# Graph layers with residual norm: ScalarE's square of the third group moved behind p_hi 7, and GpSimd's h_lo of two pairs in group 0 held behind VectorE's m_lo

## The chip, the cores and the metric

One core of one Trainium2 chip runs the kernel. The metric is the device time of one execution in microseconds (us); lower is better. Three runs of the kernel before took 514.84, 516.37 and 516.96 us, so the median is 516.37 us.

## The reference

Input x holds 128 graphs of 64 nodes with 512 features. Two layers follow each other, each with a residual and a layer norm:

```python
W = adj * adj
x = layernorm(x + einsum('bnf,nm->bmf', x, W) + bias)

z_l, z_g, v = h @ W_lang.T, h @ W_grav.T, h @ W_V.T        # h is x here
A_l = relu(zn_l @ zn_l.T) * not_eye                         # zn_l: rows of z_l over their norm
A_g = exp(-d2(z_g) / (2 sigma^2)) * not_eye
K   = w_l * rownorm(A_l * mask) + (1 - w_l) * rownorm(A_g * mask)
x = layernorm(x + (K @ v) @ W_O.T)
```

The kernel never forms z_l and z_g. It takes G = W.T W once for each side, keeps a triangular factor of it in blocks ("l_lang", "l_grav"), forms p = L h for each group, and gets h G h.T (the "gram") from p and h. W_V and W_O are multiplied into one matrix m ahead of the groups. Each fp32 operand of the large products is split into an fp16 high part and an fp16 low part (x_hi and x_lo, h_hi and h_lo, p_hi and p_lo, m_hi and m_lo), and three products of the parts replace one fp32 product.

## The kernel before

The 128 graphs are worked in 16 groups of 8 graphs (512 rows); a group is held as 4 pairs of 128 rows by 512 features. Each engine has its own instruction list, written out by hand; semaphores tie them together. `opening` is group 0, `iteration` a group after it, and the loop of L445 runs groups 1 to 12 two at a time; groups 13, 14 and 15 stand behind the loop. While TensorE works on group g, the other engines close group g-1 ("before"), form h of group g+1 ("nxt"), scale and split x of group g+2 ("split") and square x of group g+3 ("third"), whose sum of squares gives the scale of the fp16 split. Group 12 is the last that has a third, so a square of a third group stands in 12 iterations beside the opening.

TensorE (L705 to L756), for a group: the mixing product of x of the next group into the front banks (mix, L478), p of the lang side (project, L527, and diagonal_blocks, L539), mix again, p of the grav side, the attention product of the group before (attend, L677), values 0 (L575), the gram (L597), values 1 to 3, and a small product for the norm of x of the third group. The gram waits for all eight p_hi and all eight p_lo (L582, L583). Values 0 of the opening needs m_lo (L570). The last pass of project with j = 2 waits for ht_turn (L513).

ScalarE in an iteration (L958 to L1006): among other work p_hi of unit 4, the square of the third group's pair 0 (x_squares, L812 to L817, which waits for the load of x_in at L813), p_hi 5 to 7 (p_high, L833), squares 1 to 3, h_hi 2, x scaled, h_hi 3 and the copy of the gram. p_hi 5 needs TensorE's first release of the grav side's diagonal blocks, p_hi 6 and 7 the second (L551, L559).

VectorE in the opening (L1294 to L1338): p_lo 0 to 2, m_lo 0 and 1, y of pair n = 2, p_lo 3, m_lo 2 and 3, y of pair n = 3, row statistics, p_lo 4, row statistics, moments, p_lo 5 to 7, then the norm of the rows of pairs n = 2 and 3. m_lo (L1239 to L1242) reads m_f32 and m_hi, both in SBUF:

```python
dve.scalar_tensor_tensor(out=m_lo[:, k, :], in0=m_f32[:, k, :], scalar=up[:, 2:3],
                         in1=m_hi[:, k, :], op0=ALU.mult, op1=ALU.subtract).then_inc(wt_lo, 1)
```

wt_lo is raised once by each of the two low parts of l and once by each of the four m_lo, so it stands at 2 + DC = 6 when all m_lo are done.

VectorE in an iteration around the change (L1378 to L1388): p_lo 4, the residual of the group before's pair 0, p_lo 5 to 7, the norm of rows 2.

GpSimd in the opening (L1593 to L1613): ln1 of the next group's first half, x_scale, x_back, h_lo 0 and 1 (h_low, L1538, each behind its h_hi), ln1 of the second half (behind VectorE's moments), h_lo 2 and 3, t_diagonal and the rest.

SyncE issues all transfers in order (L422 to L430). For group 1 (L366 to L373): the transposes of h_hi and h_lo of pairs 0 and 2, then the copy of y into h (keep_rows, L380, behind all four h), the transposes of pairs 1 and 3, then the four copies into ht_turn (turn, L395 to L397), then the load of x_in of group 4 (L349). A transpose of an h_lo waits for GpSimd (L371).

Of the kernel before, what the change touches and what calls it, by code (L numbers as in the profile page):

```python
# [58 lines left out]
def resnorm_graph_kernel(nc, x, adj, bias, w_lang, w_grav, w_v, w_o, gate, log_sigma, out):  # L59
    B, N, D = x.shape  # L60
    DC = D // P
# [18 lines left out]
    with ctx:  # L80
# [6 lines left out]
        def sem(name):  # L87
            return ctx.enter_context(nc.semaphore(name))
# [152 lines left out]
        wt_lo = sem("wt_lo")  # L241
# [76 lines left out]
        def by_batch(tile):  # L318
            return tile[:, :].rearrange("p (b n) -> p b n", b=GB)
# [491 lines left out]
        def _(act):  # L811
            def x_squares(g, p, first=False):  # L812
                act.wait_ge(x_loaded[g.parity], g.half * 32 + 32)  # L813
                if p == 0 and not first:
                    act.wait_ge(xsum_ready, g.prev().count(1, 0))
                act.activation(x_square[:, p, :], x_in[g.parity][:, p, :], ACT.Square,  # L816
                               accum_out=xssq[:, p:p + 1]).then_inc(xssq_ready, 1)  # L817

            def x_scaled(g, p):
                act.wait_ge(xscale_ready, g.prev().count(1, 1))  # L820
                act.activation(x_in[g.parity][:, p, :], x_in[g.parity][:, p, :], ACT.Copy,  # L821
                               scale=xscale[g.parity][:, 0:1]).then_inc(xscaled_ready, 1)

            def x_high(g, p):
                act.wait_ge(l0_done, g.prev().count(2, p // 2 + 1))
                act.wait_ge(xscaled_ready, g.prev().count(4, p + 1))
                act.activation(x_hi[:, p, :], x_in[g.parity][:, p, :], ACT.Copy).then_inc(xhi_ready, 1)  # L827

            def h_high(g, n, rows=y):
                act.wait_ge(h_ready, g.count(4, n + 1))  # L830
                act.activation(h_hi[:, MIXED[n], :], rows[:, MIXED[n], :], ACT.Copy).then_inc(hhi_ready, 1)  # L831

            def p_high(g, j, first):  # L833
                if j == 0 and not first:
                    act.wait_ge(gram_done, g.prev().count(1, 1))
                act.wait_ge(proj_done, g.count(12, j + 1))
                act.activation(p_hi[:, j % 4, :, j // 4, :], by_batch(unit_bank[j]),  # L837
                               ACT.Copy).then_inc(phi_ready, 1)
# [29 lines left out]
            def kt_high(g):  # L868
                act.wait_ge(kt_done, g.count(1, 1))
                act.activation(kt_hi[:, :, :], ps_v[:, 0:PAIRS * N].rearrange("p (a n) -> p a n", a=PAIRS),  # L870
                               ACT.Copy).then_inc(kthi_ready, 1)
# [41 lines left out]
            def opening(g, nxt, split, third):  # L913
                for p in range(PAIRS):
                    x_squares(split, p)
                m_high(0)
                p_high(g, 0, True)
                p_high(g, 1, True)
                p_high(g, 2, True)
                m_high(1)  # L920
                p_high(g, 3, True)
                h_high(nxt, 0)
                h_high(nxt, 1)
                for p in range(PAIRS):
                    x_scaled(split, p)
                for j in range(4, 8):
                    p_high(g, j, True)
                x_squares(third, 0)
                x_squares(third, 1)
                x_squares(third, 2)  # L930
                h_high(nxt, 2)
                h_high(nxt, 3)
                x_squares(third, 3)
                x_high(split, 0)
                t_copy(g, True)
                x_high(split, 1)
                x_high(split, 2)
                u_high(g, 0, opening_value_bank)
                keep_blocks(g)
                u_high(g, 1)  # L940
                swap_blocks(g)
                x_high(split, 3)
                u_high(g, 2)
                u_high(g, 3)
                exponent(g)

            def iteration(g, has_prev, has_next, has_split, has_square):
                before = g.prev()
                nxt = g.next() if has_next else None
                split = nxt.next() if has_split else None  # L950
                third = split.next() if has_square else None
                if not has_prev:
                    opening(g, nxt, split, third)
                    return
                if has_split:
                    x_scaled(split, 0)
                    x_high(split, 0)
                p_high(g, 0, False)  # L958
                p_high(g, 1, False)
                if has_split:  # L960
                    x_scaled(split, 1)
                p_high(g, 2, False)
                if has_split:
                    x_scaled(split, 2)
                p_high(g, 3, False)
                if has_split:
                    x_high(split, 1)
                if has_next:
                    h_high(nxt, 0)
                    h_high(nxt, 1)  # L970
                kt_high(before)
                if has_split:
                    x_high(split, 2)
                p_high(g, 4, False)
                if has_square:
                    x_squares(third, 0)
                p_high(g, 5, False)
                p_high(g, 6, False)
                p_high(g, 7, False)
                if has_next:  # L980
                    if has_square:
                        x_squares(third, 1)
                        x_squares(third, 2)
                        x_squares(third, 3)
                    h_high(nxt, 2)
                    if has_split:
                        x_scaled(split, 3)
                    h_high(nxt, 3)
                    t_copy(g, False)
                    u_high(g, 0)  # L990
                    o_squares(before, 0)
                    o_squares(before, 1)
                    u_high(g, 1)
                    keep_blocks(g)
                    swap_blocks(g)
                    u_high(g, 2)
                    o_squares(before, 2)
                    o_squares(before, 3)
                    u_high(g, 3)
                    exponent(g)  # L1000
                    if has_split:
                        x_high(split, 3)
                    normalise(before, 0)
                    normalise(before, 1)
                    normalise(before, 2)
                    normalise(before, 3)  # L1006
                else:
                    t_copy(g, False)
                    o_squares(before, 0)
                    o_squares(before, 1)  # L1010
                    u_high(g, 0)
                    exponent(g)
                    o_squares(before, 2)
                    o_squares(before, 3)
                    u_high(g, 1)
                    u_high(g, 2)
# [504 lines left out]
        def _(pool):  # L1521
# [4 lines left out]
            def x_back(g):  # L1526
                pool.wait_ge(xscale_ready, g.prev().count(1, 1))
                pool.tensor_tensor(xback[:, :], xscale[g.parity][:, :], wscale[:, :], ALU.mult).then_inc(xback_ready, 1)
# [9 lines left out]
            def h_low(g, n, rows=y):  # L1538
                pool.wait_ge(hhi_ready, g.count(4, n + 1))
                pool.tensor_tensor(h_lo[:, MIXED[n], :], rows[:, MIXED[n], :], h_hi[:, MIXED[n], :],  # L1540
                                   ALU.subtract).then_inc(hlo_ready, 1)
# [51 lines left out]
            def opening(g, nxt, split, third):  # L1593
                pool.wait_ge(norm_copied, 3)
                pool.tensor_tensor(rnorm[:, 2:3], ssq_all[:, 2:3], minus_half[:, 2:3], ALU.pow).then_inc(norm_pow, 1)
                ln1(nxt, 0)
                x_scale(split)
                x_back(split)
                h_low(nxt, 0)
                h_low(nxt, 1)  # L1600
                ln1(nxt, 1)
                h_low(nxt, 2)
                h_low(nxt, 3)
                t_diagonal(g)
                x_low(split, 0)
                inverse_norm(g)
                norm_factors(g, True)
                x_low(split, 1)
                x_scale(third)
                x_back(third)  # L1610
                pool.wait_ge(s_ready, g.count(1, 1))
                x_low(split, 2)
                x_low(split, 3)  # L1613
# [85 lines left out]
```

## Time and profile before

| what | value |
|---|---|
| median of three runs | 516.37 us |
| profiled execution | 517.51 us |
| its span, first to last instruction | 515.7 us |
| around the span | 1.81 us |
| TensorE busy | 502.5 us (97%) |
| VectorE busy | 425.8 us (83%) |
| ScalarE busy | 408.2 us (79%) |
| GpSimd busy | 256.5 us (50%) |
| granted TensorE clock, mean | 0.996 |

Times of rows are microseconds from the span's start. Overlapping instructions of one engine (TensorE's are pipelined) are counted once in busy time. An engine's idle time is shown in brackets at the instruction that ended it, with what released it.

### The profile page before, as it was taken

The numbers are of one execution on the slowest core, as the hardware profiler recorded it, in microseconds if no ns is written. First come the engines' busy times: TensorE is split into PE (matmuls) and PEld (weight loads), VectorE is DVE, ScalarE is ACT, GpSimd is POOL, SyncE is SP. The second block draws the span as 40 slices with busy tenths as digits, with TensorE's granted clock in tenths as the row PEclk, the third lists the DMA queues.
The fourth block names the chain that finished last, engine by engine and source line by source line (L and its number), as shares of the span: only waits on it lengthen the run. The fifth ranks groups of instructions, "written<-read, shape, count | busy, mean of one in ns | idle before, by whom it ended". The sixth has DMA issues, their size and how long they took to land.

```text
span 515.7 us, 15646 instructions
## 1 busy us (share of the span) xinstructions
PE 502.5 (97%) x5858; PEld 268.9 (52%) x5858; DVE 425.8 (83%) x1006; ACT 408.2 (79%) x844; POOL 256.5 (50%) x344
## 2 busy tenths in 40 slices
PE   9999899999999999999999999999999999999993
PEld 7544454645464544646464645546464645545461
DVE  1667879797898989798998989798988989797585
ACT  0668867878989898989889898889889886947536
POOL 1336365655474655555464655654564746435021
PEclk9999999999999999999999999999999999999998
DMA  8996275593766758574756658675757563646304
GB/s 221 307 155 152 65 176 99 154 196 79 244 117 205 145 168 203 167 189 129 204 105 215 136 174 188 173 193 143 200 106 222 117 202 78 168 124 140 117 3 163
DMA packets 99884, 81.77 MB, mean 159 GB/s; under 512 B 72976, under 2 KB 77328, under 8 KB 97936
## 3 DMA queue, kind: packets, MB, share of 16 engines
q1 hardware_dynamic: 99856, 81.39, 62.7%
q8 instruction: 18, 0.29, 0.2%
q14 instruction: 10, 0.08, 0.1%
HBM read 21.27 MB, written 16.78 MB: 74 GB/s over the span
## 4 chain that ended last, share of the span: by engine, by line
PE 84%; DMA 5%; DVE 4%; SPq 3%; ACT 2%; issue 1%; POOL 1%; POOLq 0%; ACTq 0%; DVEq 0%
PE proj L575 23%; PE proj L527 17%; PE ps_t L597 8%; PE ps_k L575 7%; PE proj L539 6%; PE ps_k L527 6%; DMA x_in<-in_x 5%; PE front L478 4%; PE ps_k L539 4%; PE ps_t L539 2%; PE ps_t L677 2%; PE front L677 2%; PE proj L798 1%; PE ps_v L641 1%; DVE p_lo L1125 1%
## 5 line engine op out<-in xcount | busy, mean ns | idle before, releaser
L1535 POOL TENSOR_TENSOR x_lo<-x_in,x_hi 128x512 f16<-128x512 f32 x60 | 71.1, 1188 | 51.5 <-DVE ks_sb L1209 38.2
L1540 POOL TENSOR_TENSOR h_lo<-y,h_hi 128x512 f16<-128x512 f32 x60 | 69.6, 1180 | 48.5 <-ACT h_hi L831 48.5
L575 PE MATMUL proj<-m_hi,ht_hi 128*64 128x512 f16 x384 | 73.9, 379 | 0.0
L575 PE MATMUL proj<-m_hi,ht_lo 128*64 128x512 f16 x384 | 73.8, 379 | 0.0
L575 PE MATMUL proj<-m_lo,ht_hi 128*64 128x512 f16 x384 | 73.8, 379 | 0.0
L539 PE MATMUL proj<-ht_turn,l_turn 64*64 64x512 f16 x432 | 68.1, 379 | 0.0
L837 ACT ACTIVATE p_hi<-proj 128x512 f16<-128x512 f32 x96 | 51.5, 594 | 18.1 <-PE proj L539 18.1
L1125 DVE TENSOR_TENSOR p_lo<-proj,p_hi 128x512 f16<-128x512 f32 x96 | 60.1, 681 | 4.0 <-ACT p_hi L837 3.7
L597 PE MATMUL ps_t<-p_hi,ht_hi 128*64 128x128 f16 x512 | 43.9, 219 | 3.0 <-DVE p_lo L1125 2.8
L890 ACT ACTIVATE o<-o,nmr,rstd 128x512 f32<-128x512 f32 x60 | 43.9, 803 | 2.4 <-POOL nmr L1561 1.7
L597 PE MATMUL ps_t<-p_lo,ht_hi 128*64 128x128 f16 x512 | 43.8, 219 | 0.0
L597 PE MATMUL ps_t<-p_hi,ht_lo 128*64 128x128 f16 x512 | 43.8, 219 | 0.0
L1078 DVE SCALAR_TENSOR_TENSOR y<-front,xinv,bias_b 128x512 f32<-128x512 f32 x60 | 43.2, 741 | 0.6 <-DMA h<-y 0.4
L885 ACT ACTIVATE o_square<-o,omean 128x512 bf16<-128x512 f32 x60 | 42.7, 717 | 0.4
L821 ACT ACTIVATE x_in<-x_in,xscale 128x512 f32<-128x512 f32 x60 | 42.8, 719 | 0.0
L816 ACT ACTIVATE x_square<-x_in 128x512 bf16<-128x512 f32 x60 | 37.3, 632 | 6.9 <-DMA x_in<-in_x 6.9
L1097 DVE BATCH_NORM_STATS2 stats<-y 128x6 f32<-128x512 f32 x64 | 42.1, 679 | 0.0
L831 ACT ACTIVATE h_hi<-y 128x512 f16<-128x512 f32 x60 | 36.1, 634 | 6.7 <-DVE y L1110 6.6
L827 ACT ACTIVATE x_hi<-x_in 128x512 f16<-128x512 f32 x60 | 37.6, 628 | 0.9
L527 PE MATMUL proj<-ht_hi,l_lang_hi 128*128 128x512 f16 x96 | 36.6, 381 | 0.0
L527 PE MATMUL proj<-ht_hi,l_lang_lo 128*128 128x512 f16 x96 | 36.4, 379 | 0.0
L527 PE MATMUL proj<-ht_lo,l_lang_hi 128*128 128x512 f16 x96 | 36.4, 379 | 0.0
(286 smaller groups left out, 1562.7 us busy)
## 6 DMA issues: line engine op xcount, KB each, us to landing
x_in<-in_x SPq DMA_DIRECT2D x32, 512.0 KB, 7.8
h<-y SPq DMA_DIRECT2D x15, 1024.0 KB, 5.1
out<-o SPq DMA_DIRECT2D x15, 1024.0 KB, 5.3
ht_turn<-ht_hi SPq DMA_DIRECT2D x16, 192.0 KB, 5.0
ht_turn<-ht_lo SPq DMA_DIRECT2D x16, 192.0 KB, 3.3
ht_turn<-ht_hi SPq DMA_DIRECT2D x16, 128.0 KB, 5.0
ht_turn<-ht_lo SPq DMA_DIRECT2D x16, 128.0 KB, 4.1
w_raw_lang<-in_L_gnn_W_lang SPq DMA_DIRECT2D x4, 256.0 KB, 3.5
```

What stands on the lines that cost most here:

```text
L527: pe.matmul(unit_bank[j][:, :], a[s][:, blk(k, c), :], b[g.parity][:, k, :], start=(n == 0), stop=False, skip_group_check=True)
L539: return pe.matmul(unit_bank[4 * side + c][cols, :], w, x, start=start, stop=True, skip_group_check=True)
L575: mm = pe.matmul(at[q * N:(q + 1) * N, :], a[g.parity][:, k, rows:rows + N], b[:, k, :], start=(n == 0), stop=(n == len(passes) - 1))
L597: mm = pe.matmul(ps_t[q * N:(q + 1) * N, p * P:(p + 1) * P], t[g.parity][:, c, b * N:(b + 1) * N], a[:, c, b, :, :].rearrange("p s n -> p ...
L821: act.activation(x_in[g.parity][:, p, :], x_in[g.parity][:, p, :], ACT.Copy, scale=xscale[g.parity][:, 0:1]).then_inc(xscaled_ready, 1)
L837: act.activation(p_hi[:, j % 4, :, j // 4, :], by_batch(unit_bank[j]), ACT.Copy).then_inc(phi_ready, 1)
L885: act.activation(o_square[:, p, :], o[:, p, :], ACT.Square, scale=D ** -0.5, bias=omean[:, p:p + 1], accum_out=ovar[:, p:p + 1]).then_inc( ...
L890: act.activation(o[:, p, :], o[:, p, :], ACT.Identity, scale=rstd2[:, p:p + 1], bias=nmr2[:, p:p + 1]).then_inc(out_ready, 1)
L1078: dve.scalar_tensor_tensor(out=y[:, MIXED[p], :], in0=front[p % 2][:, :], scalar=xinv[g.parity][:, 0:1], in1=bias_b[:, :], op0=ALU.mult, o ...
L1125: dve.tensor_tensor(p_lo[:, j % 4, :, j // 4, :], by_batch(unit_bank[j]), p_hi[:, j % 4, :, j // 4, :], ALU.subtract).then_inc(plo_ready, 1)
L1535: pool.tensor_tensor(x_lo[:, p, :], x_in[g.parity][:, p, :], x_hi[:, p, :], ALU.subtract).then_inc(xlo_ready, 1)
L1540: pool.tensor_tensor(h_lo[:, MIXED[n], :], rows[:, MIXED[n], :], h_hi[:, MIXED[n], :], ALU.subtract).then_inc(hlo_ready, 1)
```

## The change

ScalarE's first square of the third group goes from between p_hi 4 and p_hi 5 to behind p_hi 7, where the other three squares stand; this holds in the 12 iterations that have a third group. In the opening, GpSimd waits for all four m_lo before h_lo 0 and 1 of group 1.

```diff
@@ -971,14 +971,11 @@
                 kt_high(before)
                 if has_split:
                     x_high(split, 2)
-                p_high(g, 4, False)
-                if has_square:
-                    x_squares(third, 0)
-                p_high(g, 5, False)
-                p_high(g, 6, False)
-                p_high(g, 7, False)
+                for j in range(4, 8):
+                    p_high(g, j, False)
                 if has_next:
                     if has_square:
+                        x_squares(third, 0)
                         x_squares(third, 1)
                         x_squares(third, 2)
                         x_squares(third, 3)
@@ -1596,6 +1593,7 @@
                 ln1(nxt, 0)
                 x_scale(split)
                 x_back(split)
+                pool.wait_ge(wt_lo, 2 + DC)
                 h_low(nxt, 0)
                 h_low(nxt, 1)
                 ln1(nxt, 1)
```

## Rows read from the trace of the kernel before

**Rows 1.** The page: busy us (share of the span) x instructions

```profile
PE 502.5 (97%) x5858; PEld 268.9 (52%) x5858; DVE 425.8 (83%) x1006; ACT 408.2 (79%) x844; POOL 256.5 (50%) x344
```

**Rows 2.** TensorE's waits: engine line <- releaser: us, times, longest

```profile
PE ps_t L597 <- DVE p_lo L1125: 2.8, 2, 1.8
```

**Rows 3.** Windows: length, busy us of PE, PEld, DVE, ACT, POOL, clock, DMA, GB/s

```profile
131.00:160.00 29.00, 29.00 (x366) 15.44 (x368) 25.49 (x61) 25.35 (x54) 16.25 (x22) 1.00 0.69 178
```

**Rows 4.** Timeline of TensorE, opening and start of group 1: start, us, what

```profile
59.31 0.38 PE L575 MATMUL ps_v<-m_lo,ht_hi 128*64 128x512 f16 x2
59.52 0.38 PE L575 MATMUL ps_v<-m_hi,ht_lo 128*64 128x512 f16 x2
61.74 0.25 PE L597 MATMUL ps_t<-p_hi,ht_hi 128*64 128x128 f16 x2 [1.83 <-DVE p_lo L1125]
...
77.25 0.38 PE L527 MATMUL proj<-ht_hi,l_lang_lo 128*128 128x512 f16 x1
```

**Rows 5.** Timeline of VectorE, opening

```profile
53.60 0.74 DVE L1078 SCALAR_TENSOR_TENSOR y<-front,xinv,bias_b 128x512 f32<-128x512 f32 x1
...
54.85 2.17 DVE L1241 SCALAR_TENSOR_TENSOR m_lo<-m_f,up,m_hi 128x512 f16<-128x512 f32 x2
...
58.21 0.67 DVE L1125 TENSOR_TENSOR p_lo<-ps_k,p_hi 128x512 f16<-128x512 f32 x1
...
59.74 1.85 DVE L1125 TENSOR_TENSOR p_lo<-proj,p_hi 128x512 f16<-128x512 f32 x3
```

**Rows 6.** Instructions of m_lo and of the row statistics: shortest/median/longest ns

```profile
L1241 DVE SCALAR_TENSOR_TENSOR m_lo<-m_f,up,m_hi x4: 739/742/1509, 52.3 to 56.3; 128x512 f16<-128x512 f32 x4
...
L1097 DVE BATCH_NORM_STATS2 stats<-y x64: 673/680/685, 17.5 to 459.8; 128x6 f32<-128x512 f32 x64
```

**Rows 7.** Timeline of GpSimd, opening

```profile
53.35 2.46 POOL L1540 TENSOR_TENSOR h_lo<-y,h_hi 128x512 f16<-128x512 f32 x2 [1.89 <-ACT h_hi L831]
59.90 0.19 POOL L1546 TENSOR_TENSOR ve<-mv,eps_ln 128x2 f32<-128x2 f32 x1 [4.08 <-DVE mv L1104]
```

**Rows 8.** Timeline of ScalarE, opening

```profile
56.60 0.60 ACT L837 ACTIVATE p_hi<-ps_k 128x512 f16<-128x512 f32 x1 [0.37 <-PE proj L539]
```

**Rows 9.** Timeline of SyncE's queue: transfers of group 1

```profile
57.27 1.27 SPq L372 DMA_TRANSPOSE ht_lo<-h_lo  x1
62.53 0.52 SPq L380 DMA_DIRECT2D h<-y  x1
63.10 3.28 SPq L372 DMA_TRANSPOSE ht_hi<-h_hi  x1
...
73.56 0.62 SPq L397 DMA_DIRECT2D ht_turn<-ht_lo  x1
```

**Rows 10.** DMA issues between 60 and 78 us: KB, us to landing

```profile
ht_turn<-ht_lo SPq DMA_DIRECT2D x1, 128.0 KB, 2.6
```

**Rows 11.** Timeline of ScalarE, group 2

```profile
114.87 0.60 ACT L837 ACTIVATE p_hi<-ps_k 128x512 f16<-128x512 f32 x1 [0.53 <-PE proj L539]
117.06 0.63 ACT L816 ACTIVATE x_square<-x_in 128x512 bf16<-128x512 f32 x1 [1.59 <-DMA x_in<-in_x]
...
117.69 1.55 ACT L837 ACTIVATE p_hi<-proj 128x512 f16<-128x512 f32 x3
```

**Rows 12.** Timeline of VectorE, group 2

```profile
116.17 0.75 DVE L1217 SCALAR_TENSOR_TENSOR o<-ps_t,ku_scale,h 128x512 f32<-128x512 f32 x1
...
118.30 1.89 DVE L1125 TENSOR_TENSOR p_lo<-proj,p_hi 128x512 f16<-128x512 f32 x3 [1.37 <-ACT p_hi L837]
```

**Rows 13.** Timeline of TensorE, group 2

```profile
115.09 0.38 PE L539 MATMUL proj<-ht_lo,l_grav_hi 64*64 64x512 f16 x1
...
119.09 0.38 PE L575 MATMUL ps_k<-m_hi,ht_lo 128*64 128x512 f16 x2
120.42 0.25 PE L597 MATMUL ps_t<-p_hi,ht_hi 128*64 128x128 f16 x2 [0.95 <-DVE p_lo L1125]
```

**Rows 14.** Squares L816 from 130 to 420 us: ScalarE idle until: us, times

```profile
  DMA x_in<-in_x: 2.9, 10
```

## The prediction

> **What bounds the kernel now.** I read four views, in this order. The page first: TensorE is busy in 97% of the span, the next engine in 83% [rows 1]. So a change in another engine's order is worth only what it gives back of TensorE's idle time. Then TensorE's waits: only p_lo makes it wait for long at the gram, twice in the whole execution, 2.8 us together [rows 2]. The timeline puts one of the two in the opening, at 61.74 us [rows 4], and the other in group 2, at 120.42 us [rows 13]. Last a window of one group's length behind the second wait: TensorE is busy in 29.00 of 29.00 us [rows 3]. From group 3 on TensorE is the bound, with no hole that the order of squares could fill. The reader is to take from this that the change has two places at most where it can pay, and that each is a chain of p_lo that ends late.
>
> **Part one, the opening.** VectorE has one unbroken chain here: m_lo 2 and 3, y, statistics, p_lo 4, statistics, moments, p_lo 5 to 7. The last three p_lo start at 59.74 and end at 61.59 [rows 5]; TensorE's gram starts 0.15 us later [rows 4]. TensorE's last value product before it started at 59.52, the one ahead of it at 59.31, so they follow each other every 0.21 to 0.22 us and the gram could have started at 59.74. The slack that VectorE may recover is 61.74 - 59.74 = 2.00 us.
>
> In that chain one m_lo took 1509 ns where the median is 742 [rows 6]. It is the third: the third and fourth together took 2.17 us from 54.85 [rows 5]. Over the same time GpSimd ran its two h_lo, from 53.35 to 55.81, and no h_lo lay beside the fourth [rows 7]. Both instructions read two SBUF tensors. I take the excess, 1509 - 742 = 767 ns, as the price of h_lo lying beside m_lo. The added wait takes it out, since both h_lo then start behind the fourth m_lo: gain 0.77 us.
>
> The Trainium skill, page "SBUF — State Buffer", section "Who interferes with whom", has a rule for this pair: a VectorE instruction with two SBUF inputs and a GpSimd instruction that reads SBUF exclude each other, and the one that comes second is blocked to the end of the first. By that rule m_lo would be late by 55.81 - 54.85 = 0.96 us, which would make the first term 0.96; the trace has 0.77, and the sum goes by the trace.
>
> What the wait delays. It is queued ahead of everything on GpSimd, so h_lo 0 starts at about 57.02 - 0.77 = 56.25 instead of 53.35 [rows 5, 7], 2.9 us later. Two h_lo took 2.46 us, so they end at 58.71. Behind them stands ln1, which waits for VectorE's moments until 59.90 now [rows 7] and until 59.13 then: 0.4 us to spare, cost nothing. If that cover were gone, each further delay of h_lo would move the norm of rows 2 and 3, but not p_lo 7, which stands ahead of it.
>
> VectorE's work beside h_lo in its new place is y, statistics, p_lo 4 and statistics again. None reads two large SBUF tensors. A y of the same kind ran at 53.60 beside h_lo in 0.74 us [rows 5], and the longest of all 64 statistics took 685 ns against a median of 680 [rows 6], though in every group some of them lie beside GpSimd's work. So I price new contention at nothing. The other end of this unknown is one instruction stretched as m_lo was, 0.77 us, and then the opening gains nothing.
>
> ScalarE's supply holds: p_hi 4 ends at 57.20 [rows 8], and p_lo 4 would start at 58.21 - 0.77 = 57.44 [rows 5].
>
> SyncE's queue. Three of its transposes are moved: that of h_lo 0, of the next h_hi behind it in the queue, and of h_lo 1. The last of them was issued at 57.27 and took 1.27 [rows 9]. Now the first can go at 56.25 + 2.46/2 = 57.48, and three of 1.27 end at 61.29. Next stands the copy of y into h, at 62.53 now [rows 9], where it waited for VectorE, and at 61.76 then. So the queue is free 0.47 us before it is wanted. The last copy into ht_turn was issued at 73.56 and landed 2.6 us later [rows 9, 10], at 76.16; TensorE's pass that needs it started at 77.25 [rows 4]. That is 1.09 us of cover, and both ends move by the same 0.77. Sum of part one: -0.77 us, bounds 0 and -0.96.
>
> **Part two, the square.** The instruction itself is kept in all 12 iterations: 0.63 us before, 0.63 us after. What changes is who stands behind its wait for the load of x_in. In group 2 ScalarE was idle 1.59 us for that load, started the square at 117.06 and the three p_hi only at 117.69 [rows 11]. VectorE was idle 1.37 us for them, and its three p_lo ran from 118.30 to 120.19 [rows 12].
>
> After the change p_hi 5 follows p_hi 4 at about 115.4. TensorE's second release came from a product that started at 115.09 and took 0.38 [rows 13], so p_hi 6 at about 115.9 has no wait. All three take 1.55 us [rows 11] and end near 116.9. VectorE's residual ends at 116.17 + 0.75 = 116.92 [rows 12]; then three p_lo of 1.89 end at 118.81. With the 0.15 us from p_lo to product that the opening showed, the gram could start at 118.96. TensorE's own stream frees it at 119.09 + 0.22 = 119.31 [rows 13]. So the wait goes whole: 120.42 - 119.31 = 1.11 us. That is more than the 0.95 us of idle because the last product's drain is counted as busy.
>
> What is late next in group 2: the squares. The first still waits for its load, until 117.06, then four of about 0.62 end near 119.5, where they ended near 121 before. h_hi 2 behind them needs the norm of rows 2, which is VectorE's next instruction behind p_lo 7 at 118.81. Both come over a microsecond earlier than now, so nothing there reaches TensorE.
>
> In the ten iterations from group 3 on the loads keep ScalarE waiting 2.9 us together, 0.29 us each [rows 14]. TensorE does not feel it now [rows 3], so the change gives nothing there. Group 1 had no such wait. The cover for this zero is that p_lo 7 is early for the gram; the move only makes it earlier. Sum of part two: -1.11 us; bounds 0, if the load's lateness is particular to this execution, and -1.11, since TensorE's own stream allows no more.
>
> **The sum.** -0.77 - 1.11 = -1.88 us. The profiled execution took 517.51 us and would take 515.63. It stands 1.14 us above the median; taken from the median, 516.37 - 1.88 = 514.49, or 514.5 us, 0.36% less.
>
> **The rivals.** (a) Only the opening pays: the late load in group 2 was an accident of the profiled execution, and the timed runs rarely have it. For it: the ten loads behind are late by 0.29 us only, and this one by 1.59. Against it: it is the first group whose load is queued behind a store, and the runs shown differ by only 2.1 us. Time: 516.37 - 0.77 = 515.6.
>
> (b) Only group 2 pays: the long m_lo has another cause, or the two h_lo stretch something else on VectorE. For it: one case of a long m_lo is thin evidence, and the y, statistics and p_lo right behind m_lo now run beside h_lo. Against it: the overlap in time is exact, and nothing in the new place has the same form. In this case the change does not do what it says. Time: 516.37 - 1.11 = 515.3.
>
> (c) Slower: SyncE's queue becomes the bound at the start of group 1. The three moved transposes now end close to the copy of y. One transpose that was issued while that copy was moving took 3.28 us instead of 1.27 [rows 9]. If all three took 3.28, the queue would be free at 57.48 + 9.84 = 67.32, 5.56 behind 61.76. The cover of 1.09 us goes first, and TensorE waits 4.47 in the project of group 1; less the 1.88 gained, that is +2.6 us, 519.0. TensorE begins to lose once the three stretch by 0.47 + 1.09 = 1.56 together, and the kernel becomes slower than before beyond 3.44. Against it: at their new time nothing else is in flight, and the one at 57.27 took 1.27.
>
> (d) More is unlocked, since ScalarE has 0.29 us more slack in each of ten groups: if a third of it reached TensorE, ten times 0.1 us and the 1.88 would give 513.5. Against it, the full windows [rows 3].
>
> **How the numbers follow.** A measurement of this kernel can tell about 0.5%, 2.6 us, from no change; the bounds are 513.8 and 519.0. Chances: forecast 0.60, (a) 0.15, (b) 0.10, (c) 0.05, (d) 0.10. The range reaches over (a), (b) and (d) and takes in that two medians of runs that spread over 2.1 us differ by some 0.7 us by themselves: 513.3 to 516.6. Faster by over 0.5% is (d) and a share of the forecast that the spread carries there: 0.14. Slower by over 0.5% is half of (c): 0.03. The rest, 0.83, is within 0.5%.
>
> **What would show it.** Right: all four m_lo near 742 ns; h_lo 0 of group 1 starting just behind the fourth; the gram of the opening 0.77 us earlier, TensorE's wait there 1.83 - 0.77 = 1.06 us; no wait for p_lo at the gram of group 2; ScalarE's wait for x_in still there but ahead of four squares, and gone from group 3 on, since the three p_hi ahead of it take 1.55 us. Wrong: a stretched y or p_lo beside the new h_lo, the copy of y later than 61.8, or a wait of TensorE for ht_turn or for h's transposes in group 1.

## The result and the profile after

The changed kernel took 514.19 us in the median of 19 runs (512.97 to 517.33); the kernel before, on the same chips, 516.55 us (514.84 to 520.45). The ratio is 0.9956 with a 95% interval of 0.9935 to 0.9976, so the kernel is faster by 0.2 to 0.65%. The profiled execution took 515.49 us with a span of 513.7, 2.0 us less than the span before.

The page of the kernel after has TensorE at 98%, and the view of its waits has lost one of the two for p_lo and gained a small one for a transfer (us in total, times, longest):

```profile
PE 502.2 (98%) x5858; PEld 268.9 (52%) x5858; DVE 424.4 (83%) x1006; ACT 407.5 (79%) x844; POOL 258.0 (50%) x344
```

```profile
PE ps_t L597 <- DVE p_lo L1122: 1.1, 1, 1.1
...
PE proj L527 <- DMA ht_turn<-ht_lo: 0.2, 1, 0.2
```

In the opening, the view of one tile's instructions (count, then shortest/median/longest ns) has the four m_lo alike, where [rows 6] had one of 1509 ns:

```profile
L1238 DVE SCALAR_TENSOR_TENSOR m_lo<-m_f,up,m_hi x4: 742/744/747, 52.0 to 55.3; 128x512 f16<-128x512 f32 x4
```

The timelines of VectorE, GpSimd and SyncE's queue after, answering to [rows 5, 7, 9]:

```profile
54.61 1.41 DVE L1238 SCALAR_TENSOR_TENSOR m_lo<-m_f,up,m_hi 128x512 f16<-128x512 f32 x2
55.93 0.75 DVE L1075 SCALAR_TENSOR_TENSOR y<-front,xinv,bias_b 128x512 f32<-128x512 f32 x1
...
58.73 1.86 DVE L1122 TENSOR_TENSOR p_lo<-proj,p_hi 128x512 f16<-128x512 f32 x3
```

```profile
56.10 2.29 POOL L1537 TENSOR_TENSOR h_lo<-y,h_hi 128x512 f16<-128x512 f32 x2 [4.89 <-DVE m_lo L1238]
58.89 0.19 POOL L1543 TENSOR_TENSOR ve<-mv,eps_ln 128x2 f32<-128x2 f32 x1 [0.51 <-DVE mv L1101]
```

```profile
57.29 1.20 SPq L372 DMA_TRANSPOSE ht_lo<-h_lo  x1
58.53 1.27 SPq L372 DMA_TRANSPOSE ht_hi<-h_hi  x1
59.84 1.26 SPq L372 DMA_TRANSPOSE ht_lo<-h_lo  x1
61.53 0.52 SPq L380 DMA_DIRECT2D h<-y  x1
```

The pair of m_lo is down from 2.17 to 1.41 us. h_lo starts behind it, ends at 58.39 and still leaves GpSimd 0.51 us idle before ln1. The last moved transpose ends at 61.10, 0.43 us ahead of the copy of y.

In group 2 the timelines of ScalarE, VectorE and TensorE after answer to [rows 11 to 13]:

```profile
114.04 0.60 ACT L837 ACTIVATE p_hi<-ps_k 128x512 f16<-128x512 f32 x1 [0.53 <-PE proj L539]
114.53 1.57 ACT L837 ACTIVATE p_hi<-proj 128x512 f16<-128x512 f32 x3
116.01 0.63 ACT L816 ACTIVATE x_square<-x_in 128x512 bf16<-128x512 f32 x1
```

```profile
116.01 1.88 DVE L1122 TENSOR_TENSOR p_lo<-proj,p_hi 128x512 f16<-128x512 f32 x3
```

```profile
104.72 0.38 PE L527 MATMUL proj<-ht_lo,l_lang_hi 128*128 128x512 f16 x1
105.26 0.39 PE L527 MATMUL proj<-ht_hi,l_lang_lo 128*128 128x512 f16 x1 [0.15 <-DMA ht_turn<-ht_lo]
...
118.26 0.38 PE L575 MATMUL ps_k<-m_hi,ht_lo 128*64 128x512 f16 x2
118.47 0.22 PE L597 MATMUL ps_t<-p_hi,ht_hi 128*64 128x128 f16 x2
```

The gram follows the last value product by 0.21 us, without a wait. The new wait for ht_turn is at 105.26, 0.54 us behind the product ahead of it. Before, the same two products were 0.36 us apart, where 0.22 is usual:

```profile
105.73 0.38 PE L527 MATMUL proj<-ht_lo,l_lang_hi 128*128 128x512 f16 x1
106.09 0.39 PE L527 MATMUL proj<-ht_hi,l_lang_lo 128*128 128x512 f16 x1
```

To compare executions I cut each at marks of TensorE: the first L527 product of group 0 ("start"), and the first gram product of groups 0 to 3. The table holds the differences of those rows' starts, the last column the span less the mark of gram 3. Each row is one execution, the profiled one; e4, e5, e6, e9 and e12 were executed only once and are compared by these stages alone.

| run | start | to gram 0 | to gram 1 | to gram 2 | to gram 3 | rest |
|---|---|---|---|---|---|---|
| before | 43.99 | 17.75 | 28.72 | 29.96 | 28.73 | 366.55 |
| after | 43.75 | 16.98 | 28.72 | 29.02 | 28.70 | 366.53 |
| e1_wait_only | 42.88 | 16.97 | 28.84 | 29.94 | 28.93 | 366.44 |
| e2_square_only | 42.93 | 17.74 | 28.72 | 28.78 | 28.70 | 366.73 |
| e3_load_first | 41.83 | 17.74 | 28.72 | 28.79 | 28.70 | 366.52 |
| e4_wait5 | 42.67 | 16.98 | 28.72 | 29.98 | 29.38 | 366.47 |
| e5_memset | 42.89 | 16.98 | 28.72 | 29.88 | 28.72 | 366.81 |
| e6_copy | 42.00 | 16.98 | 28.72 | 29.76 | 28.72 | 366.72 |
| e7_mlo_pool | 45.48 | 16.80 | 30.41 | 28.73 | 28.70 | 366.68 |
| e8_after_again | 43.60 | 16.98 | 28.72 | 28.83 | 28.70 | 366.47 |
| e9_copy4 | 42.02 | 17.54 | 28.72 | 29.89 | 28.72 | 366.51 |
| e10_after_load_first | 41.67 | 16.98 | 28.72 | 29.67 | 28.70 | 366.46 |
| e11_mlo3_pool | 42.80 | 16.79 | 28.95 | 29.88 | 28.93 | 366.55 |
| e12_before_again | 43.82 | 17.75 | 28.72 | 29.98 | 28.72 | 366.51 |

From before to after the 2.0 us are 0.24 ahead of group 0, where the change does nothing, 0.77 in the opening, 0.94 between grams 1 and 2, and 0.05 behind.

### The profile page after: what moved, and what is told of

It reads as the page before. It is cut to its first block, busy times and chain, and to the rows that moved or that the text cites. A ratio compares the mean times of both kernels' runs of the same rounds, so it can differ in the third digit from the quotient of the medians.

```text
span 513.7 us, 15647 instructions
## 1 busy us (share of the span) xinstructions
PE 502.2 (98%) x5858; PEld 268.9 (52%) x5858; DVE 424.4 (83%) x1006; ACT 407.5 (79%) x844; POOL 258.0 (50%) x344
## 4 chain that ended last, share of the span: by engine, by line
PE 90%; DVE 3%; DMA 3%; SPq 2%; issue 0%; POOL 0%; ACT 0%; POOLq 0%; DVEq 0%
PE proj L575 24%; PE proj L527 17%; PE ps_t L597 8%; PE ps_k L575 7%; PE proj L539 6%; PE ps_k L527 6%; PE front L478 4%; PE ps_k L539 4%; DMA o<-in_L_gnn_W_O 2%; PE proj L798 2%; PE ps_t L539 2%; PE ps_t L677 2%; PE front L677 2%; PE ps_v L641 1%; PE proj L765 1%; DVE p_lo L1122 1%
## 5 line engine op out<-in xcount | busy, mean ns | idle before, releaser
L1537 POOL TENSOR_TENSOR h_lo<-y,h_hi 128x512 f16<-128x512 f32 x60 | 71.6, 1213 | 46.8 <-ACT h_hi L831 41.9
L816 ACT ACTIVATE x_square<-x_in 128x512 bf16<-128x512 f32 x60 | 37.2, 641 | 1.6 <-DMA x_in<-in_x 1.5
L527 PE MATMUL proj<-ht_hi,l_lang_hi 128*128 128x512 f16 x96 | 36.6, 381 | 0.0
L527 PE MATMUL proj<-ht_hi,l_lang_lo 128*128 128x512 f16 x96 | 36.4, 379 | 0.2 <-DMA ht_turn<-ht_lo 0.2
L527 PE MATMUL proj<-ht_lo,l_lang_hi 128*128 128x512 f16 x96 | 36.4, 379 | 0.0
```

The lines of the kernel that those rows point to most:

```text
L527: pe.matmul(unit_bank[j][:, :], a[s][:, blk(k, c), :], b[g.parity][:, k, :], start=(n == 0), stop=False, skip_group_check=True)
```

## The experiments

**Each part alone.** One run with only the added wait, one with only the moved square; their edits are the two halves of the diff above.

> The wait of GpSimd alone, the square stays in its old place. Theory (the two parts are independent, each worth what its own TensorE hole gives back): from TensorE's first product of line L527 to the gram of group 0 16.98 us as with the whole change (17.75 before); TensorE idle ahead of that gram 1.07; from the gram of group 1 to that of group 2 still about 29.96, with a wait for p_lo of about 0.95 to 1.0; time about 0.8 us under the kernel before (ratio 0.9985). Rival (the timed runs seldom have the late load, so the opening is all of the gain): the stretch from gram 1 to gram 2 is 28.9 to 29.1 here too and the ratio is as low as 0.996.

> The square behind p_hi 7 alone, GpSimd without the added wait. Theory: opening as before, 17.75 us from the first L527 product to gram 0 and one m_lo near 1.5 us; gram 1 to gram 2 29.0 to 29.1 us in place of 29.96; the hole at ht_turn in group 2 near 0.15 to 0.3 us; time about 1.0 us under the kernel before (ratio 0.998). Rival (the move of the square gives nothing by itself and group 2's wait was an accident): ratio 1.000 and a stretch that varies without regard to the order.

By time the wait alone has the ratio 0.9987 (0.9966 to 1.0008) and the square alone 0.9984 (0.9965 to 1.0003); neither can be told from no change by that. The stages tell them apart: the wait alone shortens the opening to 16.97 us and leaves 29.94 between grams 1 and 2, the square alone leaves 17.74 and has 28.78, less than the 29.0 to 29.1 expected, as the hole at ht_turn was absent. The rival that the late load is rare finds no support in the profiled executions. All six further profiles with the square in its old place and the store ahead of the load have it (e1, e4, e5, e6, e9 and e12): ScalarE waits 1.24 to 1.54 us there. The kernel before once more, in the timelines of ScalarE and TensorE and the view of m_lo's instructions:

> The kernel before once more. Theory (the late load of group 2 is not an accident): ScalarE waits 1.2 to 1.6 us for x_in in group 2 and TensorE 0.6 to 1.0 us at its gram, opening 17.75 us with one m_lo near 1.5 us. What varies is the stretch ahead of group 0: the first L527 product anywhere between 42 and 45.5 us, against 43.99 before. Rival: no wait at the gram of group 2.

```profile
116.91 0.63 ACT L816 ACTIVATE x_square<-x_in 128x512 bf16<-128x512 f32 x1 [1.49 <-DMA x_in<-in_x]
```

```profile
120.27 0.25 PE L597 MATMUL ps_t<-p_hi,ht_hi 128*64 128x128 f16 x2 [0.85 <-DVE p_lo L1125]
```

```profile
L1241 DVE SCALAR_TENSOR_TENSOR m_lo<-m_f,up,m_hi x4: 739/746/1515, 52.1 to 56.1; 128x512 f16<-128x512 f32 x4
```

**Why the load is late.** On the kernel before:

```diff
-                if n > 0:
-                    store(groups[n - 1])
                 if n + 4 < G:
                     reload(groups[n + 2])
+                if n > 0:
+                    store(groups[n - 1])
```

> Before, with one edit: SyncE issues the load of x_in ahead of the store of o. The square stays ahead of p_hi 5. Theory (group 2 stalls because its load is queued behind the store of 1 MB and lands after p_hi 4): the load lands some 4 to 5 us earlier, ScalarE has no wait for x_in in any iteration, p_lo's wait at the gram of group 2 is gone, gram 1 to gram 2 about 28.9 us, opening as before at 17.75; time 1.0 us under before (ratio 0.998), unless the later store holds o back and the residual waits for it, which would show as a wait of VectorE for out<-o. Rival (the load is late for another reason, such as the issue's own wait for x_lo): ScalarE's wait of about 1.6 us at the square of group 2 stays.

The ratio is 0.9968 (0.9950 to 0.9986). In SyncE's queue the load stood behind the store before:

```profile
105.71 0.42 SPq L354 DMA_DIRECT2D out<-o  x1
106.17 2.08 SPq L349 DMA_DIRECT2D x_in<-in_x  x2
```

In the timelines of SyncE's queue and ScalarE of this run the load goes at 101.76, 13.47 us behind gram 1 instead of 15.71, and the square has no idle time before it, in this or any later group:

```profile
101.76 1.28 SPq L349 DMA_DIRECT2D x_in<-in_x  x2
103.54 0.41 SPq L354 DMA_DIRECT2D out<-o  x1
```

```profile
113.14 0.62 ACT L816 ACTIVATE x_square<-x_in 128x512 bf16<-128x512 f32 x1
```

The hole at the gram closes with the square in its old place, 28.79 us. So the late load was the cause, and its place behind the store made it late; the edit takes away both the queueing and the sharing of the transfer, and does not tell the two apart.

**Who holds whom in the opening.** GpSimd waits for three m_lo only (`pool.wait_ge(wt_lo, 1 + DC)`):

> Before, with GpSimd waiting for the first three m_lo only, so that the first h_lo is released while the fourth m_lo runs. Theory (whichever instruction starts first keeps the shared read port, the other is held): VectorE's fourth m_lo has already started, so all four stay at 742 to 750 ns, and the first h_lo is stretched instead, to 1.3 us or more against 1.16; opening 16.98 us as with the full wait. Rival (any overlap stretches m_lo): the fourth m_lo takes 0.9 to 1.5 us and the opening lies between 17.0 and 17.75.

```profile
L1241 DVE SCALAR_TENSOR_TENSOR m_lo<-m_f,up,m_hi x4: 740/742/745, 51.0 to 54.2; 128x512 f16<-128x512 f32 x4
```

```profile
L1540 POOL TENSOR_TENSOR h_lo<-y,h_hi x2: 1158/1381/1604, 54.4 to 55.9; 128x512 f16<-128x512 f32 x2
```

All m_lo keep their length, one h_lo takes 1604 ns instead of 1158: the one that comes second pays. The opening is 16.98 us, as with the full wait, so the wait for the fourth m_lo adds nothing to that for three. Then GpSimd's h_lo was held behind all four m_lo, and work of no use stood in its old place:

```diff
+                pool.wait_ge(hhi_ready, nxt.count(4, 1))
+                for n in range(4):
+                    pool.memset(o_square[:, n, :], 0.0)
+                pool.wait_ge(wt_lo, 2 + DC)
```

> Before with the full wait, and ahead of the wait GpSimd fills four 128x512 bf16 tiles with zeros, a work of no use that starts where h_lo started. Memset reads nothing. Theory (what holds m_lo is GpSimd's reading of SBUF through the port that m_lo's second input needs): every m_lo stays at 742 to 750 ns though GpSimd is busy beside it; opening near 16.98. Rival (GpSimd's being busy or its writing is enough): one m_lo that overlaps a memset is stretched past 0.9 us and the opening grows.

The other two had `for n in range(2)` and then `range(4)` of `pool.tensor_copy(o_square[:, n, :], m_f32[:, n, :])`.

> As the run with memset, but GpSimd copies two tiles of 128x512 from f32 to bf16 where h_lo started: one SBUF input in place of h_lo's two. Theory (one read of SBUF is enough to hold the port): the third m_lo is stretched again, above 1.0 us, if a copy is still running at 54.9 us; opening between 17.2 and 17.9. Rival (it takes two inputs on GpSimd): all m_lo at 742 to 750 ns and the opening near 16.98. If the copies end before m_lo 2 starts, the run says nothing of the third; then the first or second m_lo tells.

> As the run with two copies, where they ended before the third m_lo began, now with four (0.68 us each, some 2.7 us), so that the third and fourth m_lo overlap them. Theory (one SBUF read of GpSimd is enough): one m_lo is stretched past 0.9 us, or a copy is stretched by as much where m_lo came first; opening between 17.2 and 17.9 us. Rival (only a GpSimd instruction with two inputs holds m_lo): all m_lo at 742 to 750 ns and the opening at 16.98.

The timelines of GpSimd and VectorE with memset, with the m_lo of that run:

```profile
52.23 1.92 POOL L1601 MEMSET o_square<- 128x512 bf16 x4 [1.88 <-ACT h_hi L831]
```

```profile
53.75 1.41 DVE L1241 SCALAR_TENSOR_TENSOR m_lo<-m_f,up,m_hi 128x512 f16<-128x512 f32 x2
```

```profile
L1241 DVE SCALAR_TENSOR_TENSOR m_lo<-m_f,up,m_hi x4: 744/746/749, 51.2 to 54.4; 128x512 f16<-128x512 f32 x4
```

and the timelines of both with four copies, with the copies' shortest, median and longest ns:

```profile
51.37 2.94 POOL L1601 CAST o_square<-m_f 128x512 bf16<-128x512 f32 x4 [1.88 <-ACT h_hi L831]
```

```profile
52.88 1.96 DVE L1241 SCALAR_TENSOR_TENSOR m_lo<-m_f,up,m_hi 128x512 f16<-128x512 f32 x2
```

```profile
L1601 POOL CAST o_square<-m_f x4: 609/711/1065, 51.4 to 53.2; 128x512 bf16<-128x512 f32 x4
```

The memsets ran until 54.15, over the first 0.4 us of the third m_lo, and stretched nothing. Two copies ended before the third m_lo, but the first of them began at 51.34 while the second m_lo ran, until 51.69. There m_lo came first, kept its length, and the copy took 812 ns against 608 for the other. The first h_lo of the kernel before paid in the same way behind the second m_lo, 1343 ns against 1159. The views of the two copies and of the two h_lo before:

```profile
L1601 POOL CAST o_square<-m_f x2: 608/710/812, 51.3 to 52.1; 128x512 bf16<-128x512 f32 x2
```

```profile
L1540 POOL TENSOR_TENSOR h_lo<-y,h_hi x2: 1159/1251/1343, 53.4 to 54.7; 128x512 f16<-128x512 f32 x2
```

Four copies stretched the pair of m_lo from 1.41 to 1.96 us, one copy took 1065 ns, and the opening grew by 0.56 us to 17.54. The view of m_lo's instructions in that run:

```profile
L1241 DVE SCALAR_TENSOR_TENSOR m_lo<-m_f,up,m_hi x4: 743/848/1092, 50.3 to 53.8; 128x512 f16<-128x512 f32 x4
```

GpSimd's read is what m_lo waits for, one read is enough, and writing alone does not do it. The Trainium skill, page "SBUF — State Buffer", section "Who interferes with whom", states this: a VectorE instruction with two SBUF inputs contends with a GpSimd one that reads SBUF, not with one that only writes it. The trace agrees in kind. In size m_lo lost 767 ns, where full blocking to the end of h_lo would be 0.96 us. Behind the copies it was the same: the third m_lo began 0.41 us ahead of a copy's end and lost 0.20, the fourth 0.55 us ahead and lost 0.35. In all three m_lo lost the overlap less 0.20 us.

**What bounds the opening next.** On the changed kernel, GpSimd makes m_lo 2 and 3 in two steps each; the second run gives it only m_lo 3, behind VectorE's first three, and scales it with a tensor_tensor. The full edits also take these m_lo out of VectorE's list and let values 0 of TensorE wait for GpSimd's m_lo. Of the first run's edit:

```diff
-                pool.wait_ge(wt_lo, 2 + DC)
+                pool.wait_ge(wt_hi, 4)
+                for k in (2, 3):
+                    pool.tensor_scalar(m_f32[:, k, :], m_f32[:, k, :], up[:, 2:3], None, ALU.mult).then_inc(m_lo_pool, 1)
+                    pool.wait_ge(m_lo_pool, 2 * k - 3)
+                    pool.tensor_tensor(m_lo[:, k, :], m_f32[:, k, :], m_hi[:, k, :], ALU.subtract).then_inc(m_lo_pool, 1)
```

> The whole change, and m_lo 2 and 3 are made by GpSimd in two steps each (scale, then subtract), which GpSimd has idle time for; VectorE makes m_lo 0 and 1 only. Theory (VectorE's chain up to p_lo 7 bounds the gram of group 0 by 1.07 us still): the chain is 1.4 us shorter, so TensorE's wait at the gram of group 0 goes, opening 15.9 to 16.2 us against 16.98, time 1 us under the whole change's, ratio to before 0.994. Rival (GpSimd's four instructions end after 58 us, so value 0 waits for m_lo 3 or h_lo and SyncE's queue come late): the hole moves from the gram to value 0 or to ht_turn in group 1, and the time equals the whole change's or more.

> The whole change; VectorE makes m_lo 0 to 2 in a row, GpSimd makes m_lo 3 in two steps behind them and then its two h_lo. Theory (VectorE's chain sets the gram of group 0, and SyncE's queue at the start of group 1 has about 1 us to spare): the opening is 0.66 us shorter, 16.3 us, h_lo ends about 0.8 us later than in the whole change and TensorE waits no more than 0.3 us at the start of group 1; ratio 0.995. Rival (GpSimd's lateness comes through, as it did when it made two of the m_lo): gram 0 to gram 1 grows from 28.72 to 29.2 or more, and the time equals the whole change's.

Both expectations miss. Two m_lo fewer make VectorE's chain 1.3 us shorter by count, one fewer 0.66, yet the opening fell only to 16.80 and 16.79. In both VectorE now waits ahead of p_lo 4 for ScalarE's p_hi, whose source is TensorE's own blocks; in the first, the two m_lo left to VectorE also took 1.84 us beside GpSimd's reads instead of 1.41. There the second m_lo took 1178 ns and still ended 0.34 us before GpSimd's instruction did, so it was not blocked to that instruction's end. The timelines of VectorE, first with two m_lo on GpSimd, then with one:

```profile
53.77 1.84 DVE L1239 SCALAR_TENSOR_TENSOR m_lo<-m_f,up,m_hi 128x512 f16<-128x512 f32 x2
...
58.72 0.69 DVE L1123 TENSOR_TENSOR p_lo<-ps_k,p_hi 128x512 f16<-128x512 f32 x1 [0.60 <-ACT p_hi L838]
```

```profile
56.04 0.69 DVE L1123 TENSOR_TENSOR p_lo<-ps_k,p_hi 128x512 f16<-128x512 f32 x1 [0.37 <-ACT p_hi L838]
```

With two m_lo on GpSimd, h_lo ended 16.74 us behind the start instead of 14.64, and the lateness went through SyncE's queue. The timelines of GpSimd, SyncE and TensorE of that run:

```profile
53.86 2.09 POOL L1597 TENSOR_SCALAR m_f<-m_f,up 128x512 f32<-128x512 f32 x1 [0.92 <-ACT m_hi L898]
...
59.94 2.28 POOL L1536 TENSOR_TENSOR h_lo<-y,h_hi 128x512 f16<-128x512 f32 x2
```

```profile
61.13 1.20 SPq L373 DMA_TRANSPOSE ht_lo<-h_lo  x1
...
65.38 0.59 SPq L381 DMA_DIRECT2D h<-y  x1
```

```profile
74.86 0.39 PE L528 MATMUL proj<-ht_hi,l_lang_hi 128*128 128x512 f16 x1 [0.68 <-DMA ht_lo<-h_lo]
...
79.25 0.39 PE L528 MATMUL proj<-ht_hi,l_lang_lo 128*128 128x512 f16 x1 [0.55 <-DMA ht_turn<-ht_lo]
```

Gram 0 to gram 1 grew from 28.72 to 30.41 us and the ratio is 1.0009 (0.9987 to 1.0030). With one m_lo on GpSimd, gram 0 to gram 1 took 28.95 and the ratio is 0.9961 (0.9940 to 0.9982), no better than the changed kernel. In its group 2 the timeline of VectorE shows a further wait, for the copy of y into h, behind which TensorE waited 0.71 us for p_lo:

```profile
102.57 1.41 DVE L1076 SCALAR_TENSOR_TENSOR y<-front,xinv,bias_b 128x512 f32<-128x512 f32 x2 [1.64 <-DMA h<-y]
```

**The whole change once more, and with the load first.**

> The whole change once more, beside the others. Theory: opening 16.98 us, gram 1 to gram 2 29.0, ratio near 0.996. If group 2's hole at ht_turn varies between executions, it shows here.

> The whole change and SyncE's load ahead of the store. Theory (both edits heal the same late p_hi of group 2, so they do not add): opening 16.98, gram 1 to gram 2 28.7 to 28.9 us, no wait of ScalarE for x_in, ratio to before 0.996 to 0.997 as the whole change. Rival (the load's place brings more than group 2, since its run alone had the ratio 0.9968 while the square alone had 0.9984): the two add, ratio 0.995 or less, and stretches behind gram 2 come out shorter than 28.70 us.

The repeat has the ratio 0.9975 (0.9957 to 0.9993) and 28.83 us between grams 1 and 2. With the load first as well the ratio is 0.9957 (0.9937 to 0.9977): the edits do not add, as the theory had it, but its figure of 28.7 to 28.9 missed. The stretch was 29.67, for TensorE's timeline has a long wait at ht_turn, and SyncE's queue has the load 2.98 us ahead of it:

```profile
103.82 0.39 PE L527 MATMUL proj<-ht_hi,l_lang_lo 128*128 128x512 f16 x1 [0.80 <-DMA ht_turn<-ht_lo]
```

```profile
100.84 1.28 SPq L349 DMA_DIRECT2D x_in<-in_x  x2
```

Here the load was issued before the last copy into ht_turn had landed. Whether that made the copy late is not shown: e3 has the same order in the queue and no such wait.

No version that I ran can be told from the changed kernel as faster.

## Why the prediction was right, and where it was off

**The opening.** Predicted -0.77, measured 17.75 to 16.98, -0.77. The cause holds: the experiments with three m_lo, memset and copies each moved the stretch as the read port would. TensorE's wait came out at 1.07 us, predicted 1.06. Nothing was stretched in h_lo's new place, h_lo 0 started 0.08 us behind the end that the pair of m_lo has in the timeline, and SyncE's queue had 0.43 us to spare where 0.47 was expected. The 2.46 us that the prediction took for the two h_lo held a stretch of their own, of the one that ran into the second m_lo; in the new place they took 2.29, and GpSimd had 0.51 us to spare where 0.4 was expected. Rival (b) falls.

**Group 2.** The late p_hi, the cause and the cure are as predicted; rival (a) falls for the profiled executions, where all seven with the old order have the late load and the seven others have no wait for p_lo at that gram; the other timed executions have no trace. The step that was off is its size in the profiled execution. I took -1.11 for the gram's wait and said that TensorE's own stream allows no more, holding everything ahead of it fixed. The gram's wait did go whole, but the hole at ht_turn earlier in the same group grew. Before, it was 0.14 us beyond the usual 0.22; after, 0.32. So 0.18 of the 1.11 was given back, and the stretch lost 0.94.

The profiles with the old order show why holding the rest fixed was wrong. In them the two holes together were 1.06 to 1.27 us, while the one at ht_turn was anything from nothing (e6) to 0.46 us (e1): the gram waited for the late load, so a hole ahead of it cost nothing. Once the load is out of the way, each such hole counts in full: without one the stretch was 28.73 and 28.78 us (e7, e2), with 0.11, 0.32 and 0.96 us of it 28.83, 29.02 and 29.67 (e8, the changed kernel, e10). The gain can therefore be larger than 1.11 us, or much smaller. With the square moved, e2, e7 and e8 had 28.78, 28.73 and 28.83 us, which is 1.13 to 1.23 under the 29.96 before. e10 had 29.67 and e11 29.88, a gain of 0.29 and of 0.08, each with a transfer that came late.

**ScalarE's wait for x_in** was to stay ahead of four squares in group 2. It is gone: the last p_hi ended at about 116.1, and the load had landed by then. The prediction had the two within 0.2 us of each other, too close to say which comes last; in e7 the wait is there, 0.20 us. It cost nothing either way.

**From group 3 on** TensorE gained nothing, as predicted: 28.70 against 28.73 us and the same rest. ScalarE's waits for x_in there, 2.9 us before, are gone. Rival (d) falls.

**Rival (c)**, the slower one, did not happen, and its path is real: in e7 a delay of 2.1 us in h_lo went through the transposes to two waits of TensorE. Its cover was mis-sized. I counted 0.47 us in the queue and 1.09 at ht_turn, by which a delay of 2.1 would cost 0.54 us, but gram 0 to gram 1 grew by 1.69: the first wait there is for the transposed h_lo itself, at the first product of group 1, and no cover was worked out for it.

**The sum.** -1.88 us predicted; the stages give -0.77 - 0.94 - 0.05 = -1.76, and 0.24 more came from ahead of group 0, which has nothing to do with the change. The medians differ by 2.36 us, and the interval of the ratio, 1.2 to 3.4 us, holds 1.88. In the repeat they differ by 1.34, with an interval from 0.4 to 2.2 us, which holds 1.88 too, but also each part alone. So the whole times agree with the sum without settling its size; that rests on the stages. That the first median came within 0.3 us of the forecast 514.49 is in part luck.

## What to carry to other kernels

Before moving work for a suspected contention, find the one instruction that is longer than its kind and see which engine's reads lie beside it; then the gain is its excess, and the mover has to have idle time that covers the delay. A long hole in the bounding engine hides the short ones ahead of it in the same stage: when it goes, they count in full, so list those too, and the transfers that land close to their use. Where an effect is half a microsecond in five hundred, compare stages between marks of the bounding engine, not whole times.

## What the runs showed beyond that

The stretch ahead of group 0 varied from 41.67 to 45.48 us over 14 profiles of kernels that are alike there, while the opening repeated to 0.01 us and the rest behind gram 3 stayed within 366.44 to 366.81. Most of the spread of these 14 spans, 512.2 to 516.8 us, thus comes from the first 45 us, in which TensorE waits, among others, for the load of W_O (up to 1.5 us); what makes it vary was not tried.

The landing of transfers between the grams of groups 1 and 2 varies too. The hole at ht_turn in group 2 was 0.14 and 0.26 us in two executions of the kernel before, and 0.32 and 0.11 in two of the changed one. Over the kernels that have the store ahead of the load it lay between nothing and 0.46 us, and e10, with the load first, had 0.96. In e11 VectorE waited 1.64 us for the copy of y where the changed kernel waited 0.25. Three times the stretch to gram 3 was longer than 28.73 us, by 0.65 in e4 and by 0.20 in e1 and e11. Why a transfer lands late in one execution and not in the next stays open; the order of squares does not cure it.
